# Graph layer with residual and norm: gathered rows in four unequal parts, a ring of ten larger slots, and other banks for each engine in the tail

**Trace summary.** One profiled execution on the slowest core, in us unless ns is written; L12 is line 12 of the kernel. 1 busy time (PEld: TensorE's weight loads), 2 busy tenths in 40 slices (PEclk: granted clock), 3 DMA queues, 4 the chain that ended last, 5 costly groups with the idle time before them and its releaser, 6 DMA issues.

```text
span 281.8 us, 3425 instructions; the slowest of 8 cores (277.0 to 281.8 us)
## 1 busy us (share of the span) xinstructions
PE 146.7 (52%) x880; PEld 97.4 (35%) x880; DVE 154.4 (55%) x299; ACT 137.5 (49%) x262; POOL 83.3 (30%) x102
## 2 busy tenths in 40 slices
PE   0055553527367555553565583866677505155680
PEld 0011111112114111142465482875567305045560
DVE  0214444748283956659697457564546653454641
ACT  0864737467673673314632516156446735533631
POOL 8000000000000075057635253354544771430012
PEclk9999996867757757575786768657977755657796
DMA  6999999999999999999999999999999999999802
GB/s 174 293 321 344 348 344 340 344 345 340 342 342 341 301 328 334 340 339 335 340 343 343 344 339 320 316 344 337 360 343 341 331 334 349 345 330 344 359 8 76
DMA packets 13848, 89.76 MB, mean 319 GB/s; under 512 B 2730, under 2 KB 2730, under 8 KB 3184
## 3 DMA queue, kind: packets, MB, share of 16 engines
q0 software_dynamic: 8784, 54.74, 56.6%
q1 hardware_dynamic: 5040, 34.74, 37.1%
HBM read 98.63 MB, written 0.52 MB: 352 GB/s over the span
## 4 chain that ended last, share of the span: by engine, by line
DMA 48%; PE 18%; issue 14%; DVE 6%; SPq 5%; ACT 3%; POOL 2%; POOLq 1%; DVEq 1%; ACTq 0%
DMA ring<-own_t 23%; DMA ring<-rest,row_at 17%; PE ps_out L940 12%; DMA t_store<-own_t,row_at 8%; PE ps_out L888 3%; SPq L347 2%; SPq L340 2%; DVE parts L687 2%; ACT junk L472 1%; PE ps_out L983 1%; ACT ring L482 1%; DVE t_store L556 1%; POOL dinv L428 1%; PE ps_idx L931 1%; POOL ring L415 1%
## 5 line engine op out<-in xcount | busy, mean ns | idle before, releaser
L415 POOL DMA_INDIRECT ring<-rest,row_at x60 | 63.3, 1055 | 164.9 <-DVE row_at L543 92.4
L482 ACT ACTIVATE ring<-ring 128x1088 f32<-128x1088 f32 x60 | 66.1, 1104 | 28.0 <-DMA ring<-rest,row_at 27.9
L472 ACT ACTIVATE junk<-ring 128x1024 bf16<-128x1024 f32 x56 | 58.7, 1048 | 41.7 <-DMA ring<-own_t 41.7
L687 DVE TENSOR_REDUCE parts<-ring 128x1 f32<-128x960 f32 x60 | 67.9, 1147 | 16.5 <-DMA ring<-rest,row_at 10.8
L940 PE MATMUL ps_out<-support,t_store 128*128 128x128 f32 x224 | 46.1, 390 | 29.3 <-DVE support L704 29.2
L940 PEld LDWEIGHTS ps_out<-support,t_store 128*128 128x128 f32 x224 | 43.3, 297 | 31.3 <-issue 31.3
L888 PE MATMUL ps_out<-ring,hot 128*32 128x512 f32 x224 | 48.5, 1012 | 0.1
L489 ACT COPY x_t<-ps_turn 128x128 f32<-128x128 f32 x15 | 3.9, 261 | 57.7 <-PE ps_turn L948 57.7
L868 PE MATMUL ps_rank<-marks,before 128*128 128x4 bf16 x14 | 2.3, 164 | 46.2 <-DVE marks L518 46.2
L518 DVE TENSOR_SCALAR marks<-col_abs 128x4 bf16<-128x4 f32 x14 | 2.4, 169 | 42.8 <-ACT junk L472 42.7
L868 PEld LDWEIGHTS ps_rank<-marks,before 128*128 128x128 bf16 x14 | 1.4, 102 | 62.5 <-issue 62.5
(11 more groups left out here) (121 smaller groups left out, 133.5 us busy)
## 6 DMA issues: line engine op xcount, KB each, us to landing
ring<-own_t SPq DMA_DIRECT2D x28, 1024.0 KB, 29.9
own_block<-own_cols SPq DMA_DIRECT2D x4, 1024.0 KB, 33.3
ring<-rest,row_at POOLq DMA_INDIRECT x60, 17.6
base_w_bias<-consts SPq DMA_DIRECT2D x1, 640.0 KB, 19.7
out<-base_w_bias SPq DMA_DIRECT2D x2, 256.0 KB, 2.0
t_store<-own_t,row_at POOLq DMA_INDIRECT x1, 22.5
```

The lines of the kernel that those rows point to most:

```text
L415: nc.gpsimd.indirect_dma_start(out=a_load(g, h), out_offset=None, in_=rest[h], in_offset=bass.IndirectOffsetOnAxis(ap=row_at[:, g:g + 1], ...
L472: nc.scalar.activation(junk[:, k % 2], c_tile(k), ACT.Abs, accum_out=col_abs[:, k:k + 1])\
L482: nc.scalar.activation(share, share, ACT.Copy, accum_out=parts[:, g, H + h:H + h + 1])\
L687: nc.vector.tensor_reduce(parts[:, g, h:h + 1], a_part(g, h)[:, 0:V_COLS], AX_X, ALU.add)\
```

**Old kernel.**

| what | us |
|---|---|
| median of 3 runs | 283.58 (283.46 to 283.84) |
| the profiled execution, slowest core | 283.41, span 281.8 |
| spans of the 8 cores | 277.0 to 281.8 |
| busy: TensorE, VectorE, ScalarE, GpSimd | 146.7, 154.4, 137.5, 83.3 |
| one gather of a part, issue to landing, median | 17.6 |

**Reference program.**

```python
# x: 8192 x 128, adj: 8192 x 8192 (about 1 entry in 4096 is set, and the diagonal), f32
a_hat = adj + eye
dinv = sum(a_hat, axis=1) ** -0.5
support = x @ W.T + b
y = x + (dinv[:, None] * a_hat * dinv[None, :]) @ support
out = layernorm(y, axis=-1)          # eps 1e-5
```

**Modification.** The four parts of a gathered row have 2240, 2240, 2240 and 1472 columns instead of 2048 each, and VectorE's share of a part is 1048 columns (752 of the last) instead of 960. The slots grow from 2176 to 2368 words, and there are ten instead of eleven. `root(g - 3)` stands ahead of the fourth gather of group g instead of behind it. In the tail VectorE takes banks 0 and 2 and ScalarE banks 1 and 3, the other way round than before. The rarely used path for further overflow groups (`extra_group`) is fitted to the new sizes.

```diff
--- before.py
+++ after.py
@@ -47,10 +47,11 @@
 OWN_TURN_AT = (6, 7)
 OWN_SUPPORT_AT = 9
 H = 4
-PART = N // H
-
-V_COLS = 960
-RING = 11
+PARTS = (2240, 2240, 2240, 1472)
+FROM = (0, 2240, 4480, 6720)
+SLOT = PARTS[0] + F
+V_COLS = (1048, 1048, 1048, 752)
+RING = 10
 TURNS = SLOTS // 4
 CT = 8
 CHUNKS = TILES // CT
@@ -67,7 +68,7 @@
 def build_program():
     nc = bass.Bass("TRN2", target_bir_lowering=False)
     own_t = nc.dram_tensor("own_t", [REST + 1, OWN], F32, kind="ExternalInput").ap()
-    rest = [nc.dram_tensor(f"rest{h}", [REST, PART + F * (h == 0)], F32, kind="ExternalInput").ap() for h in range(H)]
+    rest = [nc.dram_tensor(f"rest{h}", [REST, PARTS[h] + F * (h == 0)], F32, kind="ExternalInput").ap() for h in range(H)]
     own_cols = nc.dram_tensor("own_cols", [P, OT, OWN], F32, kind="ExternalInput").ap()
     consts = nc.dram_tensor("consts", [P, OT + 2, F], F32, kind="ExternalInput").ap()
     out = nc.dram_tensor("out", [P, OT, F], F32, kind="ExternalOutput").ap()
@@ -82,7 +83,7 @@
         def bank(name, n=1):
             return ctx.enter_context(nc.psum_tensor(name, [P, n * BANK], F32))
 
-        ring = sb("ring", [P, RING, PART + F])
+        ring = sb("ring", [P, RING, SLOT])
         t_store = sb("t_store", [P, GROUPS, OWN])
         own_block = sb("own_block", [P, OT, OWN])
         own_support = sb("own_support", [P, OT, F])
@@ -149,10 +150,11 @@
 
         flat = own_block[:].rearrange("p k i -> p (k i)")
         extra_t = flat[:, 0:OWN]
-        extra_first = flat[:, OWN:OWN + PART + F]
-        extra_x = extra_first[:, PART:]
-        extra_a = [extra_first[:, 0:PART]] + [flat[:, OWN + F + k * PART:OWN + F + (k + 1) * PART] for k in (1, 2, 1)]
-        after_a = OWN + 3 * PART + F
+        extra_first = flat[:, OWN:OWN + SLOT]
+        extra_x = extra_first[:, PARTS[0]:]
+        extra_from = (OWN, OWN + SLOT, OWN + SLOT, OWN + SLOT)
+        extra_a = [flat[:, extra_from[h]:extra_from[h] + PARTS[h]] for h in range(H)]
+        after_a = OWN + SLOT + PARTS[1]
         extra_value = flat[:, after_a:after_a + CT * OVER_GROUPS * 3 // 2].bitcast(BF16)\
             .rearrange("p (t g c) -> p t g c", g=OVER_GROUPS, c=3)
         after_v = after_a + CT * OVER_GROUPS * 3 // 2
@@ -290,13 +292,13 @@
             return BATCHES + g * H + h
 
         def a_part(g, h):
-            return ring[:, load_no(g, h) % RING, 0:PART]
+            return ring[:, load_no(g, h) % RING, 0:PARTS[h]]
 
         def a_load(g, h):
-            return ring[:, load_no(g, h) % RING, 0:PART + F * (h == 0)]
+            return ring[:, load_no(g, h) % RING, 0:PARTS[h] + F * (h == 0)]
 
         def x_part(g):
-            return ring[:, load_no(g, 0) % RING, PART:]
+            return ring[:, load_no(g, 0) % RING, PARTS[0]:]
 
         def a_landed(g, h):
             return a_in[(g * H + h) % RING], ((g * H + h) // RING + 1) * 16
@@ -356,7 +358,7 @@
         def _(pool):
             nc.gpsimd.memset(ident[:], 0.0).then_inc(pre_set, 1)
             nc.gpsimd.memset(ones[:], 1.0).then_inc(pre_set, 1)
-            nc.gpsimd.memset(ring[:, :, PART:], 0.0).then_inc(const_set, 1)
+            nc.gpsimd.memset(ring[:, :, B * OWN:], 0.0).then_inc(const_set, 1)
             nc.gpsimd.memset(one[:], 1.0).then_inc(const_set, 1)
             nc.gpsimd.memset(neg_half[:], -0.5).then_inc(const_set, 1)
             nc.gpsimd.memset(parts[:], 1.0).then_inc(const_set, 1)
@@ -412,6 +414,8 @@
                         pool.wait_ge(a_summed, old_g * H + old_h + 1)
                         if old_h == 0:
                             pool.wait_ge(x_turned, old_g + 1)
+                    if g >= 3 and h == H - 1:
+                        root(g - 3)
                     nc.gpsimd.indirect_dma_start(
                         out=a_load(g, h), out_offset=None, in_=rest[h],
                         in_offset=bass.IndirectOffsetOnAxis(ap=row_at[:, g:g + 1], axis=0),
@@ -440,9 +444,8 @@
                 nc.gpsimd.indirect_dma_start(out=extra_t, out_offset=None, in_=own_t, in_offset=at,
                                              bounds_check=last_t, oob_is_err=False).then_inc(extra_in, 16)
                 for h in range(H):
-                    if h == H - 1:
-
-                        pool.wait_ge(extra_summed, g * H + H - 1)
+                    if h >= 2:
+                        pool.wait_ge(extra_summed, g * H + h)
                     nc.gpsimd.indirect_dma_start(out=extra_a[h] if h else extra_first, out_offset=None, in_=rest[h],
                                                  in_offset=at, bounds_check=last_row, oob_is_err=False).then_inc(extra_in, 16)
                 pool.wait_ge(extra_deg_ready, g + 1)
@@ -451,8 +454,6 @@
 
             for g in range(GROUPS):
                 gather(g)
-                if g >= 3:
-                    root(g - 3)
                 if g == EXTRA_AT + 3:
                     extra_groups(pool, extra_group)
             for g in range(GROUPS - 3, GROUPS):
@@ -478,7 +479,7 @@
 
             def sum_part(g, h):
                 act.wait_ge(*a_landed(g, h))
-                share = a_part(g, h)[:, V_COLS:]
+                share = a_part(g, h)[:, V_COLS[h]:]
                 nc.scalar.activation(share, share, ACT.Copy, accum_out=parts[:, g, H + h:H + h + 1])\
                   .then_inc(a_summed, 1)
 
@@ -498,13 +499,13 @@
                 sum_part(g, 2)
                 sum_part(g, 3)
 
-            for q in range(0, PAIRS, 2):
+            for q in range(1, PAIRS, 2):
                 act.wait_ge(out_done, q + 1)
                 for r in (2 * q, 2 * q + 1):
-                    done = nc.scalar.activation(squares[:, q + r % 2], own_rows(r), ACT.Square, scale=F ** -0.5,
+                    done = nc.scalar.activation(squares[:, r // 2 + r % 2 - 1], own_rows(r), ACT.Square, scale=F ** -0.5,
                                                 accum_out=mean_var[:, r, 1:2])
                 done.then_inc(squared, 1)
-            for q in range(0, PAIRS, 2):
+            for q in range(1, PAIRS, 2):
                 act.wait_ge(rstd_ready, q // 2 + 1)
                 for r in (2 * q, 2 * q + 1):
                     done = nc.scalar.activation(base[:, r], own_rows(r), ACT.Copy, scale=rstd[:, r:r + 1])
@@ -684,7 +685,7 @@
 
             def sum_part(g, h):
                 dve.wait_ge(*a_landed(g, h))
-                nc.vector.tensor_reduce(parts[:, g, h:h + 1], a_part(g, h)[:, 0:V_COLS], AX_X, ALU.add)\
+                nc.vector.tensor_reduce(parts[:, g, h:h + 1], a_part(g, h)[:, 0:V_COLS[h]], AX_X, ALU.add)\
                   .then_inc(v_summed, 1)
 
             def add_bias(g):
@@ -744,10 +745,8 @@
                 if g == 0:
                     extra_list()
                 for h in range(H):
-                    if h == 0:
-                        dve.wait_ge(extra_in, g * (H + 1) * 16 + H * 16)
-                    if h == H - 1:
-                        dve.wait_ge(extra_in, (g + 1) * (H + 1) * 16)
+                    if h != 1:
+                        dve.wait_ge(extra_in, (g * (H + 1) + max(h, 1) + 2) * 16)
                     nc.vector.tensor_reduce(extra_parts[:, h:h + 1], extra_a[h], AX_X, ALU.add)\
                       .then_inc(extra_summed, 1)
                 dve.wait_ge(extra_turned, g + 1)
@@ -834,7 +833,7 @@
                 for r in (2 * q, 2 * q + 1):
                     nc.vector.bn_stats(stats[:, r], own_rows(r)).then_inc(stats_ready, 1)
                 for r in (2 * q, 2 * q + 1):
-                    dve.wait_ge(stats_ready, r - q)
+                    dve.wait_ge(stats_ready, r - q + 1)
                     nc.vector.bn_aggr(mean_var[:, r], stats[:, r]).then_inc(var_ready, 1)
 
             def add_eps(f):
@@ -850,12 +849,12 @@
                 nc.vector.tensor_tensor(base[:, pair], ps_out[:, q * BANK:q * BANK + 2 * F].rearrange("p (r f) -> p r f", f=F),
                                         rstd[:, pair].unsqueeze(2).to_broadcast([P, 2, F]), ALU.mult).then_inc(normed_v, 1)
 
-            bank_var(1)
+            bank_var(0)
             add_eps(0)
-            bank_var(3)
+            bank_var(2)
             add_eps(1)
-            norm(1)
-            norm(3)
+            norm(0)
+            norm(2)
 
         @block.tensor
         def _(pe):
@@ -964,7 +963,7 @@
                                                     extra_value[:, t].rearrange("p g c -> p (g c)"),
                                                     start=c == 0 and t == 0, stop=c == CHUNKS - 1 and t == CT - 1)
                         done.then_inc(extra_listed, 1)
-                pe.wait_ge(extra_in, g * (H + 1) * 16 + H * 16)
+                pe.wait_ge(extra_in, (g * (H + 1) + 3) * 16)
                 nc.tensor.transpose(ps_turn[:, 0:P], extra_x, ident[:]).then_inc(extra_turned, 1)
                 pe.wait_ge(extra_copied, g + 1)
                 nc.tensor.matmul(ps_sup[:, 0:F], extra_x_t, w_t[:], start=True, stop=True).then_inc(extra_sup_done, 1)
@@ -1028,7 +1027,7 @@
         own_t = adj[lo:hi].T
```

(2 more changed lines are left out.)

**Forecast.** DMA transfers at some 340 GB/s were taken as the bound, so the body kept its length; tail gains of 0.05 and 0.25 us made 0.3, up to 0.5 on other cores, taken as 0.4: 283.2 us, range 282.3 to 284.4.

**Outcome.** The kernel now needs 1.1% more time.

| what | before | after |
|---|---|---|
| median, us | 283.52 (283.44 to 285.21, 6 runs) | 287.01 (286.09 to 288.88, 6 runs) |
| ratio after to before | | 1.0112, 95% interval 1.0082 to 1.0142 |
| spans of the 8 cores of the profiled execution, us | 277.0 to 281.8 | 279.2 to 284.5 |

The changed kernel is 1.1% slower. In both profiled executions core 3 is the slowest; its span grew by 2.7 us.

What follows compares the result with a forecast made beforehand.

Steps and rivals of the forecast that it cites:

- Ten slots keep the queue full: Body: gathers land at least 12.1 us after issue, a slot is worth 3.1, 9 remain; engines never dry, length unchanged.
- the way to the other side: First groups: ten slots too few when VectorE lags, some DMA engines run dry, 284.6 us; chance of slower 0.15.
- the same bytes in longer pieces move at the same rate: Body: same bytes with the same number of row pieces, DMA engines full at some 340 GB/s, so length is kept.
- A smaller last part and the exchange of banks: Tail: shorter last sums and VectorE starting with bank 0 together save 0.3 us, up to 0.5 on other cores.
- the 0.25 us of the forecast: Tail, exchange of banks: first sum with eps moves from 274.05 to about 273.8 us, the rest following by 0.25.
- 0.05 us was expected: Tail, smaller last part: scaled support some 0.22 us sooner, nearly all lost behind TensorE's overflow group; about 0.05 remains.

**Why the prediction was wrong.**

**The main cause.** The ring has one slot less. Put into the kernel before, with equal parts and the old banks, ten slots took 286.05 us against 283.97 us, ratio 1.0078 (1.0055 to 1.0101), and nine slots took 288.63 us, ratio 1.0167. The whole change measured 1.0112 (1.0082 to 1.0142). So the slot makes most of the loss; the 0.3% left between 1.0078 and 1.0112 lies within the two intervals and was not assigned. In these kernels the root of an earlier group (GpSimd's power -0.5 of its degrees) also stands ahead of the fourth gather (the third with nine slots), as in the change. This move was not run alone. With it and 36 of the 60 gathers held back, eleven slots gave a ratio of 1.0021 (1.0000 to 1.0043), so it costs at most some 0.4%, under the 0.55% at which the interval of ten slots begins, unless holding gathers back saves time.

**"Ten slots keep the queue full": this step failed.** The argument was that a gather lands 12.1 us after its issue at the least, that a slot is worth 3.1 us, and that the 9 us left mean that the DMA engines never run dry. So the slot was priced at nothing, and it cost 2.1 us. The 12.1 us were those of one core; on core 2 of the same kernel the least was 8.7 us. And a long time to landing did not keep the engines busy. On core 0 the least was 11.7 us before, 11.1 with the change and 10.3 with ten slots alone, always above the 9 us, and yet its DMA share from 125 to 140 us fell from 1.00 to 0.95 with the change and to 0.92 with ten slots alone (with nine slots to 0.77). On core 6 of the changed kernel, where the least was 7.4 us, it fell to 0.91. The time to landing is that of a gather's last DMA engine and says nothing of the first one to be out of work. In the Trainium skill, DMA: Bandwidth & Descriptors, section "Why a DMA increments its semaphore by 16 and not by 1", a DMA is said to run on up to 16 engines that finish independently. That agrees with core 0's shares of 0.95 and 0.92 while none of its gathers landed in under 10 us; no view here names the single engine that was idle.

**Where the queue is short.** At the end of the list stage GpSimd issues nothing between 121.5 and 127.3 us on core 0: it waits 3.0 us for the degrees of the own rows, raises them and clears a store (1.67 and 0.94 us). VectorE, which makes these degrees at 124.18 us and its first sum right behind them, had waited 3.24 us for a product of TensorE. These times are nearly the same with fewer slots, but fewer gathers have been issued when they come: eleven before, nine with nine slots. With eleven slots kept and only the first 24 gathers held back to the issue times of ten slots, the kernel took 284.97 us against 283.92, ratio 1.0046 (1.0022 to 1.0069); with only the other 36 held back, 284.51 us, ratio 1.0021 (1.0000 to 1.0043). That the first 24 weigh more is not shown by these times, whose intervals overlap; the DMA share of core 0 from 125 to 140 us, 0.90 with the first and 0.98 with the second, speaks for it. The prediction read the share of 1.00 from 140 to 180 us on the slowest core, and no row from the switch at 125 us or of another core. It did name the way to the other side, that DMA engines run dry while VectorE lags in the first groups, and priced it at 284.6 us, with a chance of 15% for a slower kernel. This mechanism is the one seen on cores 0 and 6; the kernel took 287.0 us.

**Why its price was too low.** The idle share is only a part. The mean rate of the eight cores from 125 to 160 us fell from 340.4 to 330.5 GB/s with the change, worth 1.0 us. Core 3, the slowest in the profiled execution, kept a share of 1.00 in that stretch and yet fell from 341 to 334 GB/s. From 160 to 250 us the mean went from 335.1 to 332.3 GB/s, worth (335.1 - 332.3) / 335.1 x 90 us = 0.8 us more, but the slowest cores lost little there: core 1 went from 337 to 336 GB/s and core 3 from 338 to 337. What core 3 lost came mostly at the very end. By 260 us it had moved 0.24 MB less than before, 0.7 us at 340 GB/s, while its last gather landed 3.2 us later. Its DMA share was 0.43 instead of 0.23 from 266 to 270 us and 0.05 instead of 0.00 from 270 to 274 us, so that few of the 16 engines were still at work. Why bytes move more slowly at a share of 1.00, why the end is more uneven, and whether the missing slot makes it so was not found. The range ended at 284.4 us and held neither of these.

**The parts.** That the same bytes in longer pieces move at the same rate stands only in this sense: ten slots with equal parts already had the low rate from 125 to 160 us (328.9 GB/s against 330.5 with the change), so the sizes are not needed to explain it. Whether they cost anything from 160 to 250 us was not tried apart. The two kernels with unequal parts, the change and the change with two early sums, moved 332.3 and 331.5 GB/s there, and all kernels with equal parts 333.9 or more, so a part of the 0.3% left may be theirs.

**The tail.** A smaller last part and the exchange of banks were to shorten the tail by 0.3 us. This step was right in kind and too low in size. From the start of the overflow product to the end of the span core 3 took 12.04 us before (269.76 to 281.8) and 11.53 us after (272.97 to 284.5): 0.5 us, where 0.3 was worked out and up to 0.5 granted. The first sum with eps came 2.19 us after the start of the last product before and 1.95 after, the 0.25 us of the forecast. The rest is that the overflow product and the last one started 1.90 us apart instead of 2.10, where 0.05 us was expected. With the exchange of banks alone the kernel took 284.75 us against 283.97, ratio 1.0018 (0.9990 to 1.0047), so a gain of this size does not show in the time, and a loss of up to 0.47% is not excluded either.

**An attempt to close the hole.** In the changed kernel two sums of the first group were moved ahead of 5 us of other VectorE work. The share of core 0 from 125 to 140 us rose from 0.95 to 0.99 and that from 140 to 160 us fell from 1.00 to 0.95; the time was 286.97 us, where the change had taken 287.01. The shortage moved on, to waits of 4.2 us on TensorE and 5.1 us on VectorE.

**What to carry to other kernels.**

A ring that feeds 16 DMA engines has to bridge the longest stretch without an issue, at the change of stages above all, and its reserve is not the least time from issue to landing; look at the DMA share and the GB/s of every core in short windows around each such stretch. Here a slot given up cost 0.78% although core 0's gathers took 15 us from issue to landing in the median. To price a smaller ring, list the stretches in which the issuing engine stands, and count the gathers that are issued before each. This way of pricing is a proposal from these runs; it was not tried on another kernel. Look at the end too: on the slowest core of the profiled execution 2.5 of the 3.2 us by which the last gather was late came in the drain.

**What the runs showed of the hardware.**

- The page's digit for the DMA share, 9 for 90% or more, stays at 9 over the whole body in the changed kernel as before, while the time grew by 1.1%.
- A DMA share of 1.00 did not mean the same rate: core 3 moved 341 GB/s before and 334 GB/s after from 125 to 160 us, both at a share of 1.00.
- The eleventh slot was worth 0.78% and the tenth 0.89% more.
- The drain at the end got uneven: on core 3 of the changed kernel the DMA share was 0.05 from 270 to 274 us, less than one of 16 engines, and the last gather landed at 272.84 us.
- The issue instruction of a gather took 3.08 us instead of its usual 0.99 us at the switch on core 0 with nine slots, and 1.92 us before. On core 3 it took 3.06 us before too, so the number of slots is not the reason. On core 0 VectorE's operations of 128x1024 ran beside it in both kernels; whether they hold it up was not tried.
